# A convolved attention: 3x3 score filter as six products per query block, or as four products over pairs of queries

## What was changed

Queries are taken in pairs. With `s0..s3` four neighbouring columns of `S0` around queries 2q and 2q+1, GpSimd forms four combinations per pair (`s1+s2`, `s2-s1`, and two outer differences) into a new tile `S4` with three buffers; the taps are combined once, ahead of the steps, into four rows of three. TensorE multiplies each combination of 128 query pairs with its band: products 1 and 2 go to one bank (`c3m`), products 0 and 3 to another (`c3o`), 8 matmuls of 129 columns a head. ScalarE copies product 2 to SBUF; VectorE forms sum and difference with product 1, adds the bank of products 0 and 3, and adds the mask and takes the minimum in one operation per parity (`tensor_tensor_reduce`; the sign is turned, and ScalarE's exponential has scale -1). Scores are multiplied and masked four heads ahead, two heads in a row. Band reads have four rows in place of three. In ScalarE's order the copy of product 2 of head u+1 stands ahead of the exponentials of head u.

```diff
@@ TensorE
-                for u in range(-2, len(CONV) + 1):
+                for u in range(-AHEAD, len(CONV) + 1):
...
-                        b = take(("c3", u + 1), (e3_ready, u + 1))
                         pe.wait_ge(band_in[(u + 1) % BR], due(band_in[(u + 1) % BR], it, (u + 1) // BR))
-                        pe.wait_ge(s0_ready, due(s0_ready, it, u + 1))
-                        for i2 in range(2):
-                            n = 0
-                            for jt in range(2):
-                                for tap in range(3):
-                                    lo = jt * (P - 1)
-                                    last = mm(b[:, i2 * T + lo:i2 * T + lo + P + 1],
-                                              S0[:, (u + 1) % SR, jt, i2 * P + tap:i2 * P + tap + P],
-                                              band[:, (u + 1) % BR, tap, jt:jt + P + 1][:, ::-1],
-                                              start=n == 0, stop=n == 5, skip_group_check=True)
...
+                        pe.wait_ge(s4_ready, due(s4_ready, it, u + 1))
+                        for part, read in enumerate((pq_ready, base_ready)):
+                            w = ("c3m", "c3o")[part]
+                            b = take((w, u + 1), (read, u + 1))
+                            for j, n in enumerate(((1, 2), (0, 3))[part]):
+                                for jt in range(2):
+                                    lo = j * T + jt * (P - 1)
+                                    last = mm(b[:, lo:lo + P + 1], S4[:, (u + 1) % DR, n, jt, :], band[:, (u + 1) % BR, n, jt:jt + P + 1][:, ::-1],
+                                              start=j == 0 and jt == 0, stop=j == 1 and jt == 1, skip_group_check=True)
+                            last.then_inc(full_of((w, u + 1)), 1)
@@ ScalarE
+                def second_product(u):
...
+                    copy(third[:, u % 2, :], bank_of(("c3m", u))[:, T:2 * T]).then_inc(third_ready, 1)
+
+                second_product(0)
                 for u in range(len(CONV) + 1):
+                    if u + 1 < len(CONV):
+                        second_product(u + 1)
                     if u < len(CONV):
-                        exponentials(u, u, 2, T, e3_ready, p3_ready)
+                        exponentials(u, u, 2, T, e3_ready, p3_ready, sign=-1.0)
@@ VectorE
+                def kept_scores(n):
...
+                    if n >= SR:
+                        dve.wait_ge(s4_ready, due(s4_ready, it, n - SR))
+                    tt(S0[:, n % SR, :, 1:T + 1], b[:, :].rearrange("p (j i) -> p j i", j=2), keepT[:], ALU.mult).then_inc(s0_ready, 1)
...
-                        softmax_input(u + 1, b, 2, T, far[:], e3_ready)
...
+                        for i, op in enumerate((ALU.add, ALU.subtract)):
+                            last = tt(e[:, i, :], bank_of(("c3m", n))[:, 0:T], third[:, n % 2, :], op)
+                        last.then_inc(pq_ready, 1)
...
+                        tt(E[:, n % ER, :], E[:, n % ER, :], bank_of(("c3o", n))[:, :], ALU.add).then_inc(base_ready, 1)
...
+                        v.memset(fence[:], 0.0)
+                        for i in range(2):
+                            last = v.tensor_tensor_reduce(e[:, i, :], e[:, i, :], far[:, i, :], 1.0, HUGE, ALU.add, ALU.min, mx[:, n % ER, i:i + 1])
+                        last.then_inc(e3_ready, 1)
+                    if 0 <= u and u % 2 == 0 and u + AHEAD < len(CONV):
+                        kept_scores(u + AHEAD)
+                        kept_scores(u + AHEAD + 1)
@@ GpSimd
+                for u in range(len(CONV)):
...
+                    pool.wait_ge(s0_ready, due(s0_ready, it, u))
+                    if u >= DR:
+                        pool.wait_ge(full_of(("c3o", u - DR)), full_at(("c3o", u - DR), it))
+                    s = S0[:, u % SR]
+                    middle, after = (s[:, :, i:i + T].rearrange("p j (q e) -> p j q e", e=2)[:, :, :, 0] for i in (1, 2))
+                    for n, op in ((1, ALU.add), (2, ALU.subtract)):
+                        g.tensor_tensor(S4[:, u % DR, n], after, middle, op)
+                    last = g.tensor_tensor(S4[:, u % DR, 0:4:3].rearrange("p e j q -> p j q e"), s[:, :, 0:T].rearrange("p j (q e) -> p j q e", e=2),
+                                           s[:, :, 2:T + 2].rearrange("p j (q e) -> p j q e", e=2), ALU.subtract)
+                    last.then_inc(s4_ready, 1)
```

More of the change, by code:

```diff
@@ L42 @@
 BR = 4
+DR = 3
+NW = 4
+HUGE = 3e38
+AHEAD = 4
 ROW = P + GW - 1
@@ L131, in bass_cross_local_conv_mix_kernel @@
         mask_i = weight("mask_i", [P, 2, C], a["mask_1x1xSxS2_ik0"].rearrange("(k p) n -> p k n", p=P), I32)
-        weight("far_u", [P, 2, T // 4], a["far"].rearrange("(k p) n -> p k n", p=P), I32)
+        weight("far_u", [P, 2, T // 4], a["far"].rearrange("(p e) n -> p e n", p=P), I32)
         weight("farT_u", [P, 2, T // 4], a["farT"].rearrange("(k p) n -> p k n", p=P), I32)
@@ L198, in bass_cross_local_conv_mix_kernel @@
         S0 = carve(h_cols, 0, [P, SR, 2, T + 2])
-        band = carve(qk_cols, 4 * NT * P, [P, BR, 3, GW])
+        band = carve(qk_cols, 4 * NT * P, [P, BR, NW, GW])
+        S4 = carve(o_cols, 0, [P, DR, NW, 2, P])
+        third = sb("third", [P, 2, T])
         XR = carve(qk_cols, 4 * NT * P, [P, 2, KD, NB * T])
@@ L202, in bass_cross_local_conv_mix_kernel @@
         sg = carve(h_cols, 0, [P, 2, D])
-        rows_d = nc.dram_tensor("tap_rows", [B * H * 3, ROW], F32)
+        rows_d = nc.dram_tensor("tap_rows", [B * H * NW, ROW], F32)
         eh = carve(o_cols, 0, [P, HS, HB, HIST])
@@ L226, in bass_cross_local_conv_mix_kernel @@
         kp = carve(h_cols, 2 * D, [B, H, 9])
-        taps = carve(h_cols, 2 * D + H * 9, [B, H * 3, 3])
+        taps = carve(h_cols, 2 * D + H * 9, [B, H, NW, 3])
+        outer = carve(h_cols, 2 * D + H * 9 + H * NW * 3, [B, H, 3])
         km = sb("km", [B, 2, H])
@@ L265, in bass_cross_local_conv_mix_kernel @@
         rows_zero = sem("rows_zero")
+        pq_ready, third_ready, base_ready = signal("pq_ready", len(CONV)), signal("third_ready", len(CONV)), signal("base_ready", len(CONV))
+        s4_ready = signal("s4_ready", len(CONV))
         x_in, ctx_in = signal("x_in", 1, 16), signal("ctx_in", 1, 16)
@@ L301, in bass_cross_local_conv_mix_kernel @@
         feat_a, feat_v = signal("feat_a", NF * NB), signal("feat_v", NF * NB)
-        NSM = len(CROSS) + DEPTH * len(LOCAL) + len(CONV)
+        NSM = len(CROSS) + DEPTH * len(LOCAL)
         sm_masked = signal("sm_masked", NSM)
@@ L686, in heads_to_tokens @@
                         last.then_inc(full_of(("zk", bb, i2)), 1)
-                for u in range(-2, len(CONV) + 1):
-                    if u % 2 == 0 and u + 2 < len(CONV):
-                        pair = [(u + 2 + i, CONV[u + 2 + i][1], take(("s3", u + 2 + i), (s0_ready, u + 2 + i))) for i in range(2)]
-                        bb = CONV[u + 2][0]
+                for u in range(-AHEAD, len(CONV) + 1):
+                    if u % 2 == 0 and u + AHEAD < len(CONV):
+                        pair = [(u + AHEAD + i, CONV[u + AHEAD + i][1], take(("s3", u + AHEAD + i), (s0_ready, u + AHEAD + i))) for i in range(2)]
+                        bb = CONV[u + AHEAD][0]
                         for jt in range(2):
@@ L702, in _ @@
                     if 0 <= u + 1 < len(CONV):
-                        b = take(("c3", u + 1), (e3_ready, u + 1))
                         pe.wait_ge(band_in[(u + 1) % BR], due(band_in[(u + 1) % BR], it, (u + 1) // BR))
-                        pe.wait_ge(s0_ready, due(s0_ready, it, u + 1))
-                        for i2 in range(2):
-                            n = 0
-                            for jt in range(2):
-                                for tap in range(3):
-                                    lo = jt * (P - 1)
-                                    last = mm(b[:, i2 * T + lo:i2 * T + lo + P + 1],
-                                              S0[:, (u + 1) % SR, jt, i2 * P + tap:i2 * P + tap + P],
-                                              band[:, (u + 1) % BR, tap, jt:jt + P + 1][:, ::-1],
-                                              start=n == 0, stop=n == 5, skip_group_check=True)
-                                    n += 1
-                        last.then_inc(full_of(("c3", u + 1)), 1)
+                        pe.wait_ge(s4_ready, due(s4_ready, it, u + 1))
[8 more added lines that the diff above has]
+                            last.then_inc(full_of((w, u + 1)), 1)
                     if 0 <= u < len(CONV):
@@ L814, in features, with exponentials @@
                     ins.then_inc(feat_a, 1)
-                def exponentials(u, n, groups, width, scores, probs, total=None):
+                def exponentials(u, n, groups, width, scores, probs, total=None, sign=1.0):
                     act.wait_ge(scores, due(scores, it, n))
@@ L821, in exponentials @@
                         if total is None:
-                            last = f(e, e, ACT.Exp, bias=mx[:, u % ER, g:g + 1])
```

(80 more changed lines are left out.)

## The computation

```python
attn  = einsum('bhqd,bhkd->bhqk', q, k) * scale
attn0 = where(causal_mask, 0.0, attn)              # 256 x 256 per head
# one 3x3 kernel per sequence and head, from a softmax over historical data
attn  = conv(attn0, kernels, padding 1, one group per (b, h))
attn  = where(causal_mask, -inf, attn)
p     = softmax(attn); out = (p @ v) @ proj_W + proj_b
```

## Where the time went without the edit

| what | value |
|---|---|
| time, median of 3 runs | 7493.46 us (7490.6 to 7494.21) |
| the profiled execution's own time / its span | 7498.2 us / 7496.3 us |
| busy share of the span: PE, VectorE, ScalarE, GpSimd | 90%, 55%, 39%, 15% |
| filter matmuls (L712), all steps | 12288 instructions, 1505.0 us busy |
| VectorE wait ahead of the causal addition (L1159), all steps | 1069.6 us, of it 1068.6 us on the bank of L712 |
| VectorE, PSUM or SBUF 128x512 times mask (L1367) | 685 ns each |
| VectorE, 128x256 with one operand in PSUM (L1153) | 424 ns each |
| TensorE, granted clock in the filtered attention of one step (3260 to 3420 us) | 1.00 |

### Its profile

One profiled execution on the slowest core, in us unless ns is written; L12 is line 12 of the kernel. 1 busy time (PEld: TensorE's weight loads), 2 busy tenths in 40 slices (PEclk: granted clock), 3 DMA queues, 4 the chain that ended last, 5 costly groups with the idle time before them and its releaser, 6 DMA issues.

```text
span 7496.3 us, 118386 instructions
## 1 busy us (share of the span) xinstructions
PE 6719.7 (90%) x42014; PEld 5339.3 (71%) x42014; DVE 4111.9 (55%) x9175; ACT 2903.9 (39%) x7456; POOL 1089.8 (15%) x1187
## 2 busy tenths in 40 slices
PE   6699898989989899898999989899898998989899
PEld 3477686776867677686776867677686776867677
DVE  4554655556455555655556455555656556455555
ACT  1243434344243443434344243443434334243443
POOL 0210302102021110302102021110202102021110
PEclk7799999999999999999999999999999999999999
DMA  3001010010100001010010100001010010100001
GB/s 103 7 5 35 4 29 14 11 32 2 35 7 20 23 5 35 4 29 14 10 33 1 36 7 19 24 5 32 7 28 15 10 33 1 36 7 20 23 5 34
DMA packets 247042, 149.82 MB, mean 20 GB/s; under 512 B 14980, under 2 KB 244228, under 8 KB 246404
## 3 DMA queue, kind: packets, MB, share of 16 engines
q1 hardware_dynamic: 246404, 141.47, 7.3%
HBM read 131.44 MB, written 9.99 MB: 19 GB/s over the span
## 4 chain that ended last, share of the span: by engine, by line
issue 61%; PE 23%; DVE 9%; POOL 5%; ACT 2%; POOLq 0%; SPq 0%; DVEq 0%; DMA 0%; ACTq 0%
PE bank L458 4%; PE bank L469 4%; POOL e_cols L1459 2%; PE bank L661 2%; PE bank L633 2%; PE bank L612 2%; DVE h_cols L1247 2%; PE bank L580 2%; DVE ss L1234 1%; PE bank L619 1%; PE bank L712 1%; POOL rstd L1450 1%; DVE o_cols L1256 1%; PE bank L393 1%; PE bank L441 1%
## 5 line engine op out<-in xcount | busy, mean ns | idle before, releaser
L822 ACT ACTIVATE e_cols<-e_cols,mx 128x256 f32<-128x256 f32 (+1 forms) x2048 | 860.7, 474 | 1807.9 <-DVE mx L1161 1807.9
L712 PEld LDWEIGHTS bank<-qk_cols,h_cols 128*128 128x128 f32 x12288 | 1416.8, 192 | 196.3 <-issue 143.6
L712 PE MATMUL bank<-qk_cols,h_cols 128*128 128x129 f32 x12288 | 1505.0, 279 | 32.7 <-DVE h_cols L1367 12.0
L1159 DVE TENSOR_TENSOR e_cols<-bank,far_m 128x512 f32<-128x512 f32 x512 | 354.1, 692 | 1069.6 <-PE bank L712 1068.6
L1161 DVE TENSOR_REDUCE mx<-e_cols 128x2 f32<-128x512 f32 (+2 forms) x1152 | 736.2, 639 | 39.4
L458 PE MATMUL bank<-w_qkv,F 128*128 128x512 f32 x1536 | 685.1, 595 | 42.6 <-DVE h_cols L1247 31.6
L1474 POOL TENSOR_TENSOR h_cols<-h_cols,rotl 128x256 f32<-128x256 f32 x512 | 543.4, 1080 | 804.7 <-DVE h_cols L1247 804.7
L1450 POOL TENSOR_TENSOR rstd<-rstd,half 128x2 f32<-128x2 f32 x160 | 111.9, 699 | 3704.2 <-DVE rstd L1113 3704.2
L469 PE MATMUL bank<-F,w_w 128*128 128x256 f32 x2816 | 621.0, 379 | 23.4 <-DVE F L1146 23.4
L830 ACT COPY e_cols<-bank 128x512 f32<-128x512 f32 (+1 forms) x1024 | 581.0, 567 | 117.9 <-PE bank L619 107.0
L469 PEld LDWEIGHTS bank<-F,w_w 128*128 128x128 f32 x2816 | 527.0, 189 | 102.6 <-ACT F L813 30.0
(11 more groups left out here) (216 smaller groups left out, 10262.0 us busy)
## 6 DMA issues: line engine op xcount, KB each, us to landing
qk_cols<-tap_rows SPq DMA_DIRECT2D x512, 195.0 KB, 3.1
xin<-in_x SPq DMA_DIRECT2D x17, 512.0 KB, 3.5
out<-y SPq DMA_DIRECT2D x16, 512.0 KB
w_qkv<-in_L_ffn_wqkv SPq DMA_DIRECT2D x2, 1536.0 KB, 9.6
w_w<-in_w1p SPq DMA_DIRECT2D x2, 1408.0 KB, 13.4
ctxT<-in_ctxT SPq DMA_DIRECT2D x16, 154.0 KB, 3.1
tap_rows<-F SPq DMA_DIRECT2D x3, 514.0 KB, 7.2
w_w<-in_w2p SPq DMA_DIRECT2D x2, 768.0 KB, 13.3
```

Of the source, the lines that this page charges most:

```text
L712: last = mm(b[:, i2 * T + lo:i2 * T + lo + P + 1], S0[:, (u + 1) % SR, jt, i2 * P + tap:i2 * P + tap + P], band[:, (u + 1) % BR, tap, jt:j ...
L822: last = f(e, e, ACT.Exp, bias=mx[:, u % ER, g:g + 1])
L1159: tt(e, b[:, 0:groups * width].rearrange("p (g n) -> p g n", g=groups), mask, ALU.add).then_inc(sm_masked, 1)
```

## Timing with the edit

The kernel now needs 0.53% more time.

The changed kernel takes 7533.97 us (median of 5 runs, 7524.88 to 7538.7), the kernel before 7494.21 us beside it. The ratio is 1.0053, with a 95% interval of 1.0039 to 1.0066: slower by half a per cent, about 40 us, where 190 us less were forecast. The profiled execution has a span of 7536.8 us (before 7496.3 us).

A forecast was written before the change was run, and what follows sets the result against it. TensorE was taken to set the pace at 4.57 us a head; 240 us saved over the heads, less 50 us for the steps' starts and last heads, made 190 us: 7300 us predicted, range 7130 to 7450 us, chance 0.83 for faster.

The forecast's parts named there:

- What bounds a head before: Filtered attention: TensorE sets the pace at 4.57 us a head; four of twelve matmuls go, 0.98 us a head, 500 us.
- The wait that eats part of it: TensorE ahead of the turn: copy and exponentials, some 1.45 us, against 0.98 us of outer products; about 0.5 us idle a head.
- The size of the saving a head: Filtered attention: 0.47 us saved a head of the 0.98 us taken off TensorE, 240 us in all.
- The forecast head of 4.1 us: Filtered attention: a head was to take about 4.1 us after the change, in place of 4.57 us.
- The cost outside the quiet heads: Each step starts later and its last head has a longer chain: about 3 us a step, 50 us in all.
- its work, 2.06 us a head before and about 3.1 us after, fits: VectorE: work rises from 2.06 to about 3.1 us a head (0.69 + 0.84 + 0.69 + 0.84 us), which fits.
- the stretch that the prediction read: Filtered attention before the change: 21 heads in 96 us, TensorE waiting only 1.3 us ahead of the filter.
- Its three operations: GpSimd's combinations: 2 x 0.72 + 1.27 = 2.7 us a head by the plain rows, hidden.
- The rival given, GpSimd at 4.9 us a head: GpSimd beside busy VectorE needs 4.9 us a head, setting a pace above 4.57 us: about 7720 us; slower had chance 0.13.
- The branch with GpSimd at 4.3 us a head: GpSimd's three operations take 4.3 us by the rate of L1474, would just become the pace and leave about 7430 us.

## Looking back

### Why the prediction was wrong

**What bounds a head before: right.** TensorE set the pace, and four matmuls of twelve took 0.9 us a head off it (2.93 to 2.0 us).

**The wait that eats part of it: right, and shown.** It was predicted that TensorE would stand still about 0.5 us a head, because ScalarE's copy and two exponentials follow the middle products and the transposes wait for them. It stands still 0.44 us a head, 211 us in all. In the changed kernel with two further matmuls a head left out, the quiet heads 1 to 17 of a step still took 65.8 us (65.7 us in the changed kernel) and the wait doubled to 428 us: TensorE no longer sets the pace there.

**The size of the saving a head: wrong.** The prediction took 0.47 us as what is left of 0.98 us, 240 us in all. Measured are (68.13 - 65.73)/16 = 0.15 us over heads 1 to 17, and 0.24 us between heads that wait for nothing else (4.09 us against 4.33 us). Of the 2.94 - 2.05 = 0.89 us that the filter of such a head lost, 0.46 us became the wait and 0.15 us was an overlap that is gone: in the kernel before the transposes begin 0.15 us before the products end, and now there is a gap on that side. Heads 1 to 17 get less still, because some of them wait for kept scores (1.3 us a step). Over 512 heads the difference to 0.47 us is an estimated 118 to 164 us. The forecast head of 4.1 us did come out (65.73/16 = 4.11 us), but by luck: it was taken off 4.57 us, a mean that includes heads with side work, while a quiet head took 4.26 us. Nor is the copy alone to blame for the wait: with the exponentials put ahead of the copy it fell from 211 to 110 us, but the exponentials then waited for VectorE's minimum, and the kernel took 7554.06 us.

**The cost outside the quiet heads: wrong, and the main cause of the loss.** The prediction put 3 us a step on the start and the end and nothing on the middle; of VectorE it said that its work, 2.06 us a head before and about 3.1 us after, fits. That is a sum of work, and the step that failed: it leaves out what stands behind this work in VectorE's order. The start and the end cost 1.4 and 1.0 us, near the forecast. The middle, heads 17 to 25, where VectorE also finishes the first sequence, takes 44.35 us on average in place of 39.03 us: 5.3 us a step, 85 us in all. VectorE's chain on a head, from the first sum to the end of the second minimum, takes 2.7 us on average and 3.2 us on head 20, where addition and maximum took 1.4 us (0.69 us each), and the side work that empties PSUM banks stands behind it. TensorE waits 5.1 us a step for this side work, where it waited 1.3 us before; in the step shown 2.41 us of it is for one bank.

The sign of it was there: the 1.3 us that TensorE waited ahead of the filter in the stretch that the prediction read were waits for just these operations (L1351 0.7, L1153 0.6). Putting this side work ahead of the sums, with no work changed, made the kernel take 7431.53 us: 102 us less than the changed kernel, and 65 us or 0.85% less than the kernel before. So the order of VectorE's side work cost more than the 40 us of the loss, and gives back 102 of the 230 us between forecast and measurement. What the change is worth against a kernel before with the same order was not measured; that kernel's 20.7 us of waiting for the same work make it an estimated 44 to 65 us.

**The clock was not in the sum.** Behind the 2.41 us wait the filter of one head took 3.81 us in place of 2.05 us, with a granted clock of 0.50 (1.2 GHz). Nine useless matmuls a step, put into the two long waits of a step (for that bank, and for GpSimd ahead of the first product), kept the clock at 1.00 behind both and gave 7459.89 us, 74 us less. The Trainium skill, "TensorE: Matmul & The Clock Gate", Part 1, says that the array's clock falls to 1.2 GHz when the engine has been idle and comes back with work; the trace agrees, 0.50 in the windows behind the wait and 1.00 with the added matmuls.

**GpSimd: half right.** Its three operations were put at 2.7 us by the plain rows and hidden; they take 2.52 us and GpSimd waits for input. That it would slow VectorE was not priced: with the combinations formed for three of 32 heads only, which leaves the filter of the others out of the result, the mask-and-minimum fell from 562 to 421 ns on average and the kernel took 7458.0 us, 76 us less. The rival given, GpSimd at 4.9 us a head, did not happen; the time came out on that side for another reason. The branch with GpSimd at 4.3 us a head did not happen either; by its own terms it gives about 7410 us, not 7430 us. The gains of 102, 74 and 76 us were measured one at a time and need not add up: the side work, the clock and GpSimd all act in heads 17 to 25. Why the rest of the span came 18.9 us shorter stays open.

### What to carry to other kernels

When work is taken off the engine that sets the pace, look for the next loop through the other engines first: here the middle products, ScalarE's copy and exponentials, the transposes and the matmuls behind them took 4.1 us a head, within 0.3 us of the old pace, so about half of the saved 0.9 us a head became a wait and a quarter was gained. Then look at what stands behind the lengthened chain in an engine that works in order, and not only at the sum of its work: side work that frees a shared bank paid here ahead of the chain, where VectorE waits anyway (its wait ahead of the sums fell from 459.3 to 314.1 us with the side work there). A wait like the 2.41 us of TensorE here is to be priced with the lower clock that follows it.

### What was not expected of the hardware

An operation of VectorE with both operands in SBUF (the mask-and-minimum) took 421 ns beside a nearly idle GpSimd and 562 ns on average beside GpSimd's combinations: half of them at most 422 ns, one 1255 ns; the sums, of the same shape but with one operand in PSUM, stayed at 417 to 420 ns. The Trainium skill, "GPSIMD Engine Reference", section 1, states that GpSimd's SBUF interfaces are shared with VectorE, with contention for instructions with two SBUF inputs; both rows agree with that.

More work on TensorE made the kernel faster: nine matmuls more a step, 144 in all, went with 74 us less, since the granted clock stayed at 1.00 behind them.
